# Windowed attention: score matmuls by 64 queries on four parts of the TensorE array, without 64 of the masked keys

### What is the reference?

```python
bq = q.reshape(B, w, WS, DIM_HEAD) * SCALE                     # WS = 128
bk = look_around(k.reshape(B, w, WS, DIM_HEAD), PAD_VALUE)     # 384 keys to a window
...                                                            # rotary factors on both
window_mask = (bq_k - WS * LOOK_F > bq_t) | (bq_t > bq_k + WS * LOOK_B) | pad_mask
sim = jnp.einsum('bwid,bwjd->bwij', bq, bk)
sim = jnp.where(window_mask, NEG, sim)
attn = jax.nn.softmax(sim, axis=-1)
out = jnp.einsum('bwij,bwjd->bwid', attn, bv)
```

### Which lines change?

Each score matmul of 128 queries becomes two of 64 queries. They write partitions 0 to 63 and 64 to 127 of the same bank, so that with two heads four matmuls of 64 channels by 64 queries go to four parts of the array. In the inner windows the first 64 queries leave out the last 64 of the 384 keys, and the last 64 queries the first 64: these are masked for all of them. So an inner window streams 320 keys and not 384; the first and the last window of a sequence keep their 256. The semaphore is raised once for each head, by the second matmul. Since a part of each bank is no longer written by the scores, VectorE sets the four score banks to zero once at the start.

```diff
--- before.py
+++ after.py
@@ -109,7 +109,7 @@
     g = semaphores(nc, 'att', 'x_in', 'x_keep', 'xt_pe', 'xh_act', 'xl_dve', 'pj_pe', 'sq_act', 'rot_dve',
         'rot_pool', 'raw_dve', 'ss_dve', 'rl_act', 'rn_act', 'kn_pool', 'qt_pe', 'qt_dve', 'kt_pe', 'kt_act',
         'sc_pe', 'sm_dve', 'e_act', 'rc_dve', 'exn_pool', 't_pe', 'pt_act', 'pt_dve', 'pv_pe', 'ot_act', 'op_pe',
-        'op_dve', 'y_out', 'w1_act', 'w1_pool', 'scale_in', 'trig_in', 'ident_in', 'wo_in', 'trig_dve', 'zero_pool',
+        'op_dve', 'y_out', 'w1_act', 'w1_pool', 'scale_in', 'trig_in', 'sc_dve', 'ident_in', 'wo_in', 'trig_dve', 'zero_pool',
         'mask_pool', 'wh_act', 'wl_pool', 'wl_dve')
     norm = Norm(nc, 'ln1', mem)
     whi, wlo, xhi, xlo = (mem['whi'], mem['wlo'], mem['xhi'], mem['xlo'])
@@ -202,6 +202,12 @@
             channel_multiplier=-1).then_inc(g['mask_pool'], 1)
         e.affine_select(out=nxt, in_=nxt, compare_op=ALU.is_ge, fill=MASKED, base=0, pattern=[[-1, WS]],
             channel_multiplier=1).then_inc(g['mask_pool'], 1)
+
+    def dve_score_banks(e):
+        for j in range(2):
+            for h in range(2):
+                last = e.memset(SC[j][h][:, :], 0.0)
+        last.then_inc(g['sc_dve'], 1)
 
     def dve_tables(e):
         e.wait_ge(g['scale_in'], 32)
@@ -280,6 +286,8 @@
         last.then_inc(g['kt_pe'], 1)
 
     def pe_scores(e, i, m, par, w):
+        if m == 0 and w == 0:
+            e.wait_ge(g['sc_dve'], 1)
         if w == 0:
             e.wait_ge(g['kt_act'], m + 1)
         for j in range(2):
@@ -289,8 +297,13 @@
             if j == 0 and due(i - 2):
                 e.wait_ge(g['pt_dve'], i - 2)
             for h in range(2):
-                e.matmul(SC[j][h][:, 0:width], qT[par][rows(h), (w + j) * WS:(w + j + 1) * WS],
-                    kT[par][rows(h), lo * WS:(hi + 1) * WS], start=True, stop=True).then_inc(g['sc_pe'], 1)
+                for a in range(2):
+                    first, wide = (a * DH, width - DH) if lo < w + j < hi else (0, width)
+                    queries = (w + j) * WS + a * DH
+                    last = e.matmul(SC[j][h][a * DH:(a + 1) * DH, first:first + wide],
+                        qT[par][rows(h), queries:queries + DH],
+                        kT[par][rows(h), lo * WS + first:lo * WS + first + wide], start=True, stop=True)
+                last.then_inc(g['sc_pe'], 1)
 
     def pe_transpose_weights(e, i, w, h, follows):
         lo, hi, width = span(w)
@@ -733,6 +746,7 @@
 
         @block.vector
         def _(e):
+            dve_score_banks(e)
             for k in range(2):
                 dve_x(e, 0, k)
             dve_weights_low(e, 0)
```

### Where does the old version spend its time?

How to read it: one execution, slowest core, us unless ns; L and a number is a source line. 1 busy time by engine, 2 the same in 40 slices (tenths; PEclk the granted TensorE clock), 3 DMA queues, 4 the chain that set the end, 5 groups by cost and what they waited for, 6 DMA issues and landing times. The chain is left out here.

```text
span 3115.9 us, 56168 instructions
## 1 busy us (share of the span) xinstructions
PE 2972.7 (95%) x18095; PEld 2381.2 (76%) x18095; DVE 2360.4 (76%) x6841; ACT 2164.3 (69%) x5670; POOL 1658.1 (53%) x2226
## 2 busy tenths in 40 slices
PE   7999999999999999999999997699999999999996
PEld 6777777777777777777777775478888888888885
DVE  6877877877877877877877875787777777777775
ACT  5666766766766766765766764477888888888884
POOL 5655655655655654654655654334555555555555
PEclk9999999999999999999999999799999999999998
DMA  2000000000000000000000001200000000000000
GB/s 83 8 15 21 8 15 21 8 15 15 15 15 15 15 15 15 15 15 15 15 15 15 8 21 36 74 14 8 14 15 14 15 21 21 14 15 15 8 15 21
DMA packets 51202, 57.23 MB, mean 18 GB/s; under 512 B 3008, under 2 KB 48592, under 8 KB 50912
## 3 DMA queue, kind: packets, MB, share of 16 engines
q1 hardware_dynamic: 47904, 50.67, 5.0%
q10 hardware_dynamic: 3008, 2.98, 0.3%
HBM read 36.86 MB, written 16.78 MB: 17 GB/s over the span
## 5 line engine op out<-in xcount | busy, mean ns | idle before, releaser
L614 POOL TENSOR_SCALAR a_ex<-a_ex,a_rc 128x384 f32<-128x384 f32 (+1 forms) x1024 | 531.4, 532 | 713.8 <-DVE a_rc L525 713.7
L420 ACT ACTIVATE a_ex<-a_sm,a_nm 128x384 f32<-128x384 f32 (+1 forms) x1024 | 572.2, 560 | 67.3 <-DVE a_nm L518 55.1
L518 DVE CUSTOM_DVE_ANT_0 a_sm<-sc,a_mask,a_rn 128x384 f32<-128x384 f32 (+1 forms) x1024 | 530.4, 544 | 9.3 <-PE sc L292 9.3
L426 ACT ACTIVATE a_pt<-tp 128x256 f32<-128x256 f32 (+1 forms) x512 | 220.0, 430 | 306.4 <-PE tp L309 306.2
L261 PE MATMUL pj<-a_whi,a_xhi 128*128 128x384 f32 x1024 | 391.6, 382 | 7.2 <-DVE a_wlo L187 4.2
L1681 POOL TENSOR_TENSOR b_alo<-b_ring,b_ahi 128x512 fp32r<-128x512 f32 x128 | 169.4, 1323 | 412.0 <-DVE b_ring L1510 373.4
L598 POOL TENSOR_TENSOR a_qr<-a_ra,a_rb 128x256 f32<-128x256 f32 x512 | 369.3, 735 | 12.2 <-DVE a_rb L498 9.0
L261 PE MATMUL pj<-a_whi,a_xlo 128*128 128x384 f32 x1024 | 348.0, 340 | 0.0
L261 PE MATMUL pj<-a_wlo,a_xhi 128*128 128x384 f32 x1024 | 347.2, 339 | 0.0
L292 PE MATMUL sc<-a_kT,a_qT 64*128 64x384 f32 (+1 forms) x2048 | 345.2, 455 | 1.4 <-DVE a_pt L530 0.7
L318 PE MATMUL qk<-a_pt,a_v 128*64 128x384 f32 (+1 forms) x2048 | 303.9, 437 | 26.1 <-DVE a_pt L530 23.9
(11 more groups left out here) (233 smaller groups left out, 8046.3 us busy)
## 6 DMA issues: line engine op xcount, KB each, us to landing
a_xres<-x SPq DMA_DIRECT2D x16, 512.0 KB, 3.9
y<-a_res SPq DMA_DIRECT2D x16, 512.0 KB, 2.9
b_y<-y SPq DMA_DIRECT2D x16, 512.0 KB, 3.8
a_xin<-x SPq DMA_DIRECT2D x15, 512.0 KB, 4.0
out<-b_y SPq DMA_DIRECT2D x15, 512.0 KB, 2.9
a_xin<-wqkv SPq DMA_DIRECT2D x8, 256.0 KB, 2.8
a_stage<-wqkv SPq DMA_DIRECT2D x3, 384.0 KB, 10.0
a_ot<-wqkv ACTq DMA_DIRECT2D x3, 384.0 KB, 12.5
```

The lines of the kernel that those rows point to most:

```text
L420: e.activation(ex[h][w][:, 0:width], sm[h][w % 2][:, 0:width], ACT.Exp, bias=nm[:, w, h:h + 1], scale=-1.0, accum_out=rs[:, w, h:h + 1]).t ...
L426: e.activation(pt_window(0, w), blocks(TP, w), ACT.Copy).then_inc(g['pt_act'], 1)
L518: e.tensor_tensor_reduce(out=sm[h][w % 2][:, 0:width], in0=SC[w % 2][h][:, 0:width], in1=mem['mask'][:, off:off + width], scale=rn[:, par, ...
L614: e.tensor_scalar(row, row, 0.0, rc[:, w, h:h + 1], ALU.add, ALU.mult).then_inc(g['exn_pool'], 1)
```

### How fast was the old version?

| | |
|---|---|
| measured times | 3114.57, 3116.45, 3116.84 us, median 3116.45 |
| the profiled execution | 3117.74 us, span 3115.9 us |
| busy in the span | TensorE 2972.7 us (95%), its weight loads 2381.2 (76%), VectorE 2360.4 (76%), ScalarE 2164.3 (69%), GpSimd 1658.1 (53%) |
| attention, 0 to 1890 us | TensorE 1831.0 us, VectorE 1461.3, ScalarE 1242.1, GpSimd 1041.0; granted TensorE clock 1.00 |
| score matmuls (L292) | 2048 records, 345.2 us busy by the page, mean 455 ns |
| largest wait of TensorE in attention (L318, values) | 26.1 us, of it 23.9 us for VectorE's copies of the transposed weights (L530) |

### What was expected?

The prediction took TensorE to bound the attention nearly everywhere: 27 us saved on scores, less 7 us for two slow pairs and some 3 us for handing over matmuls, leaves 17 us, so 3099 us, range 3088 to 3125.

### Faster or slower?

About level: a run takes 0.49% less time than it did.

The change made the kernel faster: 3100.59 us median of 6 runs (3097.64 to 3101.18) against 3115.93 us for the kernel before (6 runs, 3112.09 to 3116.84). The ratio is 0.9951, with a 95% interval of 0.9938 to 0.9964, so 15.3 us, or 11 to 19. The profiled execution of the changed kernel took 3097.64 us.

A forecast was written before the change was run, and what follows sets the result against it.

The forecast's parts named there:

- Four parts at once: In the attention's scores: four matmuls of 64 by 64 were assumed to run side by side, as the two heads do.
- The rival: In the scores: only two parts run at once, 1.93 us a half against 1.07, about 3336 us; slower overall had 0.29.
- The size of the scores' saving: In the inner windows' scores: 64 keys fewer save 107 ns for each half, 27 us over 256 halves.
- handing over twice as many matmuls: In the scores: a cost of some 3 us in all for the doubled number of matmuls.
- the predicted term: In a half's scores: 107 ns saved, two records one after the other at 54 ns for 64 keys.
- these loads are hidden: In the scores: the doubled number of weight loads was assumed to hide behind the streaming; no separate size given.
- The zeroing of the banks: At start-up: zeroing four banks falls where VectorE waits for input; no time was counted for it.
- The pairs with the maxima: In two of eight head pairs VectorE's order sets the pace at 13.02 us: no gain counted, 7 us taken off.
- The other six pairs: In the remaining head pairs TensorE sets the pace, so time the scores give back should mostly reach the end.
- The prediction's 17 us: For the whole kernel: the net gain left from 27 us after 7 us and some 3 us come off.

### Why was the prediction right, and which of its terms were off?

**The cause of the outcome.** The change splits each score matmul into two of 64 queries and leaves out 64 masked keys of each inner window, and it took 15.3 us off (3115.93 to 3100.59 us). Mostly that is because an inner window streams 320 keys and not 384 while TensorE is what most of the attention waits for. With the shorter stream alone, for matmuls of 128 queries, the kernel took 3101.14 us where the kernel before took 3117.95; with the split into four parts alone, at the full 384 keys, it took 3112.51. Of one sequence of the attention (118.47 us) the shorter stream alone took off 0.98 us, the split alone 0.37 and both together 1.19.

**Four parts at once: right.** The prediction assumed that four matmuls of 64 by 64 run side by side as two of 64 by 128 had. They do: four score matmuls start within the same 0.05 us where two did. The rival, that only two run at a time, was priced at some 3336 us and is ruled out. The Trainium skill, "TensorE: Matmul & The Clock Gate", section "Part 3: Packing small matmuls — row/col tiling", has packed matmuls start some 4 ns apart for each part; the slices of 50 ns here agree with it, and can't resolve 4 ns.

**The size of the scores' saving: too small.** The prediction put 0.107 us on a half (64 keys, by the difference of a 384-key and a 256-key matmul) and took off some 3 us in all for handing over twice as many matmuls. Measured from start to start, a half's scores fell from 1.28 to 1.13 us, by 0.14 to 0.15. With the shorter stream alone it was 1.17 us (0.11 less, the predicted term), with the split alone 1.23 us (0.04 to 0.05 less). So the split costs nothing, where 3 us were put on it, and gives a bit. The rows point at the weights of 64 queries, which load faster (132 ns and not 186). The first record of a half (256 keys) fell from 480 to 427 ns, by the 53 ns by which its load fell, from 182 to 129; later records of 256 keys took 376 ns with either load, so these loads are hidden, as the prediction assumed. That the first load is the reason is read from these records, whose ends are modelled, and was not tested by itself. Over 256 halves TensorE's saving is 36 to 38 us, not 27 less 3.

**The zeroing of the banks: right.** VectorE zeroes the four banks from 0.90 to 3.01 us, and then waits for its first input until 9.40 us. ScalarE's first copy of the attention output starts at 47.22 us, before the change at 47.36.

**The pairs with the maxima: right, and shown.** The prediction counted no gain in the two head pairs of eight in which VectorE also takes the maxima of the finished rows, as they took 13.02 us with TensorE idle for 0.32 us. They still take 13.02 to 13.03 us after the change. With the maxima left out on both sides these pairs take 12.71 us before and 12.41 us after, and the change is worth 25.1 us and not 15.3; by the end of the attention in the traces it is 28.35 and not 20.38 us, 8.0 us more, and by the sequence 1.8 and not 1.2 us.

**The other six pairs: not all of them gave.** The prediction let the saving through in all of them. ScalarE's copy of the attention output comes once in each pair. By its starts one sequence went from 118.47 us, here before,

```profile
527.79 0.60 ACT L432 ACTIVATE a_ot<-qk 128x512 f32<-128x512 f32 x1 [1.87 <-PE qk L318]
...
646.26 0.60 ACT L432 ACTIVATE a_ot<-qk 128x512 f32<-128x512 f32 x1 [1.87 <-PE qk L318]
```

to 117.28 us. By pairs, in the order in which the kernel works through them:

| pair of a sequence, us | before | after | gain |
|---|---|---|---|
| sixth, with half of the next sequence's input | 13.21 | 12.98 | 0.23 |
| seventh, with the other half | 13.73 | 13.50 | 0.23 |
| eighth | 12.71 | 12.42 | 0.29 |
| first, with the output projection of the sequence before | 26.47 | 26.20 | 0.27 |
| second, with the layer norm's statistics | 14.04 | 14.03 | 0.01 |
| third | 12.26 | 12.10 | 0.16 |
| fourth and fifth, with the maxima | 13.03, 13.02 | 13.03, 13.03 | 0 |

The pair behind the output projection did not get shorter either: there VectorE also takes the statistics of the layer norm, and its rows name it as the one that sets the pace. From its second residual addition to the rotation with which it opens the next pair (`a_ra`), these are the rows before:

```profile
760.78 0.69 DVE L538 TENSOR_TENSOR a_res<-qk,a_xres 128x512 f32<-128x512 f32 x1 [5.09 <-PE qk L329]
...
771.45 0.17 DVE L525 RECIPROCAL a_rc<-a_rs 128x2 f32<-128x2 f32 x1 [0.86 <-ACT a_ex L420]
...
776.53 0.42 DVE L497 TENSOR_TENSOR a_ra<-pj,a_rot 128x256 f32<-128x256 f32 x1 [0.27 <-ACT a_sq L405]
```

and after:

```profile
752.07 0.69 DVE L551 TENSOR_TENSOR a_res<-qk,a_xres 128x512 f32<-128x512 f32 x1 [5.09 <-PE qk L342]
...
762.74 0.17 DVE L538 RECIPROCAL a_rc<-a_rs 128x2 f32<-128x2 f32 x1 [0.86 <-ACT a_ex L433]
...
767.79 0.42 DVE L510 TENSOR_TENSOR a_ra<-pj,a_rot 128x256 f32<-128x256 f32 x1 [0.27 <-ACT a_sq L418]
```

15.75 us and 15.72 us, with the same waits for ScalarE in between (0.86 and 0.27 us). That is read from the traces and was not tested by taking the statistics out. For the pair behind it, which gave 0.16 of 0.29 us, and for the two with the input, which gave 0.23, the rest was not traced to one wait.

**The sum.** Eight pairs at 0.29 us are 2.32 us a sequence. Of these 0.58 were lost to the two pairs with the maxima, 0.28 to the pair behind the output projection, 0.13 to the next, 0.12 to the two with the input and 0.02 to the one with the projection. That leaves 1.19 us a sequence, or 19 us for 16. The attention ended 20.4 us earlier in the traces, and the rest lies in the first sequence: there the granted clock was 0.50 for a few microseconds (81.5 to 84.5 us and a little on both sides) in the trace of the kernel before, and stayed at 1.00 in that of the changed kernel. The traces don't show that the change is the reason. In the trace of the changed kernel without the maxima, which does the same work in the first sequence, the clock fell there too, and the pair of heads took 16.19 us where it took 14.58 with the clock kept: so the drop is worth 1.6 us. The medians give 15.3 us, with an interval of 11 to 19, so the rows lie at its upper end.

The prediction's 17 us were close because two errors had opposite signs, which is luck: too small a saving on TensorE (24 and not 36 to 38 us), and too much of it let through (six pairs of eight, where what came through, 1.19 of 2.32 us, is that of about four).

### What carries over to other kernels?

The price of a matmul's columns is read best from two forms of the same line (384 and 256 keys: 509 and 402 ns), and the price of a group from the start of its first to the start of what follows, not from busy time. When the busiest engine is busy for 95% of the time, look at the repeating unit piece by piece: pieces whose length stays the same to a hundredth when that engine gets faster are paced by another. Here two of eight were, by the runs without the maxima, and a third by its rows. The split into parts of the array that run at the same time was had for nothing here, at twice the instructions; what it buys is the freedom to give each part another range. And one trace on each side can differ by a drop of the clock, so compare units that repeat and not only the ends.

### What was not expected of the hardware?

Sixteen score matmul records and sixteen weight loads were issued in the 1.13 us of a half, 35 ns for each, and nothing shows that TensorE's feed held them up. And a load of 64 columns took 129 to 133 ns where one of 128 took 182 to 187, the same whether the stream was 384 or 320 keys. The Trainium skill, "TensorE: Matmul & The Clock Gate", section "LDWEIGHTS (loading the stationary operand)", sets the load time by the number of columns, at 1.2 columns a ns. By an estimate from that rule 64 columns fewer are 53 ns, and the traces have 53. The whole load of 64 columns would be 53 ns by it too, where the traces have 129: the difference between the two sizes fits, the absolute time does not.
